# A decoder's first two stages: when queries and keys are signalled, where two norms stand, and four extra products

## The edit

TensorE raises a new semaphore, `a_qk`, after the queries' and keys' products, ahead of the values' products; `heads` and ScalarE's query step wait for it. The norms of groups 2 and 3 move from the head of rounds 0 and 1 to a place behind the maxima (VectorE) and the exponentials (ScalarE) of that round. The load of groups 2 and 3 of X gets a semaphore of its own, and the waits for the small weights (VectorE, GpSimd, TensorE) no longer include it. In round -1 of stage two TensorE makes two products that nothing reads ahead of the first queries and two behind the first keys.

```diff
@@ p1_vector
             def heads(g):
-                v.wait_ge(s("a_qkv"), g + 1)
+                v.wait_ge(s("a_qk"), g + 1)
                 v.tensor_scalar(kT[0:HS, 0, 0:G * T], PS[0:HS, 3, 0:G * T], a_bqk[:, 1:2], None,
                                 ALU.add).then_inc(s("a_k"), 1)
+                v.wait_ge(s("a_qkv"), g + 1)
                 v.tensor_tensor(p1v[g % 2], PO[0:T, 0, 0:G * HS].rearrange("p (j h) -> p j h", j=G),
                                 bcast(a_bv[:], 1, G), ALU.add).then_inc(s("a_v"), 1)
...
             norm_in(1)
-            v.wait_ge(s("ld_a"), 16 * 4)
+            v.wait_ge(s("ld_a"), 16 * 3)
             for g in range(NG + 1):
-                if g < 2:
-                    norm_in(g + 2)
                 if ours(g - 2):
                     residual(g - 2)
                     norm_out(g - 2)
...
                 if ours(g):
                     maxima(g)
+                if g < 2:
+                    if g == 0:
+                        v.wait_ge(s("ld_x2"), 16)
+                    norm_in(g + 2)
                 if ours(g - 2):
                     shift_out(g - 2)
@@ p1_scalar
             for g in range(NG + 1):
-                if g < 2:
-                    norm_in(g + 2)
...
                 if ours(g):
-                    act.wait_ge(s("a_qkv"), g + 1)
+                    act.wait_ge(s("a_qk"), g + 1)
                     act.activation(qT[0:HS, 0, 0:G * T], PS[0:HS, 2, 0:G * T], ACT.Identity, scale=HS ** -0.5,
                                    bias=a_bqs[:]).then_inc(s("a_q"), 1)
...
                     last.then_inc(s("a_probs"), 1)
+                if g < 2:
+                    norm_in(g + 2)
@@ p1_tensor, projections
-                        pe.matmul(PS[0:HS, 2 + i, 0:G * T], a_wqk[:, k, i, :], xnT[:, k, :],
-                                  start=k == 0, stop=k == KD - 1)
+                        last = pe.matmul(PS[0:HS, 2 + i, 0:G * T], a_wqk[:, k, i, :], xnT[:, k, :],
+                                         start=k == 0, stop=k == KD - 1)
+                last.then_inc(s("a_qk"), 1)
@@ p2_tensor
+            def spare(n):
+
+                for i in range(n):
+                    pe.matmul(PS[0:96, i % 2, 0:NK * T], ident[:, 0:96], x_w[:, i % 2, 0:NK * T], start=True, stop=True)
+
             def body(r, par):
+                first = isinstance(r, int) and r == -1
...
                     weighted(r - 1, 1 - par, 1, 0)
+                if first:
+                    spare(2)
                 if has(r + 1):
                     at_least(pe, "x_xnT", r + 2)
                     at_least(pe, "x_oTc", r - 1)
...
                     keys(r + 1, 1 - par, 0)
+                if first:
+                    spare(2)
@@ sync engine
-                sp.dma_start(X[:, 2 * G:B, :], a["x"][2 * G:B].rearrange("b t d -> t b d")).then_inc(s("ld_a"), 16)
+                sp.dma_start(X[:, 2 * G:B, :], a["x"][2 * G:B].rearrange("b t d -> t b d")).then_inc(s("ld_x2"), 16)
@@ gpsimd
-            gp.wait_ge(s("ld_a"), 16 * 4)
+            gp.wait_ge(s("ld_a"), 16 * 3)
```

More of the change, by code:

```diff
@@ L480, in p1_tensor @@
                     if g == 1:
-                        pe.wait_ge(s("ld_a"), 16 * 4)
+                        pe.wait_ge(s("ld_a"), 16 * 3)
                     output(g - 1)
```

## What the kernel has to compute

```python
def _layernorm(x, axis=-1, eps=1e-05):
    m = jnp.mean(x, axis=axis, keepdims=True)
    v = jnp.var(x, axis=axis, keepdims=True)
    return (x - m) / jnp.sqrt(v + eps)
...
    def _L0_attn_ref(x, wq, bq, wk, bk, wv, bv, wo, bo):
        ...
        q = x @ wq + bq
        k = x @ wk + bk
        v = x @ wv + bv
        scale = 1.0 / math.sqrt(H)
        w = jnp.einsum('bqh,bkh->bqk', q, k) * scale
        ...
        w = w + mask
        w = jax.nn.softmax(w, axis=-1)
        z = jnp.einsum('bqk,bkh->bqh', w, v)
        z = z @ wo + bo
        return z
...
    x = x + _L0_attn_ref(_layernorm(x, axis=-1), L0_attn_wq, ...)
    x = x + _L0_xattn_ref(_layernorm(x, axis=-1), ctx_1024, ...)
    x = x + _L0_ffn_ref(_layernorm(x, axis=-1), ...)
    x = x + _L1_attn_ref(_layernorm(x, axis=-1), ...)
    x = x + _L1_xattn_ref(_layernorm(x, axis=-1), ctx_1024, ...)
    x = x + _L1_ffn_ref(_layernorm(x, axis=-1), ...)
    return x
```

## Where the time went without the edit

| what | value |
|---|---|
| time, median of 3 runs | 1120.93 us (1120.67 to 1121.18) |
| the profiled execution's own time | 1119.33 us |
| its span, first to last instruction | 1117.5 us |
| TensorE (PE) busy | 1061.7 us, 95% |
| VectorE (DVE) busy | 694.4 us, 62% |
| ScalarE (ACT) busy | 569.3 us, 51% |
| GpSimd (POOL) busy | 437.3 us, 39% |
| chain that ended last, by engine | PE 78%, DVE 15%, ACT 3%, issue 2%, DMA 1% |
| granted TensorE clock, whole span | 0.997 |
| granted clock and PE busy, 9 to 19 us | 1.00, 8.76 us |
| granted clock and PE busy, 19 to 31 us | 0.72, 7.80 us |
| granted clock and PE busy, 31 to 42 us | 1.00, 10.52 us |

### Its profile

How to read it: one execution, slowest core, us unless ns; L and a number is a source line. 1 busy time by engine, 2 the same in 40 slices (tenths; PEclk the granted TensorE clock), 3 DMA queues, 4 the chain that set the end, 5 groups by cost and what they waited for, 6 DMA issues and landing times.

```text
span 1117.5 us, 30331 instructions
## 1 busy us (share of the span) xinstructions
PE 1061.7 (95%) x12222; PEld 754.6 (68%) x12222; DVE 694.4 (62%) x1714; ACT 569.3 (51%) x1031; POOL 437.3 (39%) x362
## 2 busy tenths in 40 slices
PE   4989999999999999899999999989999999989998
PEld 2556777777777777676656666666666666656665
DVE  5456666666666666437657777744555555578887
ACT  2454566656566665532234555546666666632221
POOL 5579999999999995111000000001111111000000
PEclk9999999999999999999999999999999999999999
DMA  7413122121212202100000000001000002000000
GB/s 206 136 71 105 53 91 91 52 89 64 90 60 80 89 14 79 35 12 1 1 1 2 2 0 0 1 15 30 28 27 27 16 25 71 19 5 1 24 15 29
DMA packets 25968, 49.04 MB, mean 44 GB/s; under 512 B 8775, under 2 KB 17668, under 8 KB 23348
## 3 DMA queue, kind: packets, MB, share of 16 engines
q1 hardware_dynamic: 22868, 27.02, 8.2%
q0 software_dynamic: 3040, 21.17, 5.2%
HBM read 44.51 MB, written 1.84 MB: 41 GB/s over the span
## 4 chain that ended last, share of the span: by engine, by line
PE 78%; DVE 15%; ACT 3%; issue 2%; DMA 1%; SPq 0%; ACTq 0%; POOL 0%; POOLq 0%; DVEq 0%
PE PS L573 8%; PE PS L566 5%; PE PO L590 5%; PE PS L1490 4%; PE PT L604 4%; PE PO L1507 4%; PE PO L986 3%; PE PT L1528 3%; PE PS L964 3%; PE PT L622 3%; PE PO L1547 3%; PE PT L1240 2%; PE PO L1541 2%; DVE prob L814 2%; PE PO L596 2%
## 5 line engine op out<-in xcount | busy, mean ns | idle before, releaser
L814 DVE TENSOR_REDUCE prob<-PS 112x2 f32<-112x224 f32 (+1 forms) x256 | 158.5, 662 | 101.6 <-PE PS L573 94.3
L736 ACT ACTIVATE big<-PS 125x896 f32<-125x896 f32 x128 | 117.7, 919 | 117.8 <-PE PS L573 117.8
L566 PE MATMUL PS<-big,qm 32*112 32x487 f32 x512 | 137.3, 611 | 10.8 <-DVE prob L814 6.7
L573 PE MATMUL PS<-qm,big 32*125 32x112 f32 (+1 forms) x2048 | 140.9, 276 | 0.4 <-issue 0.4
L573 PEld LDWEIGHTS PS<-qm,big 32*125 32x125 f32 (+1 forms) x2048 | 118.4, 180 | 1.8 <-issue 1.7
L229 POOL TENSOR_TENSOR tick_g<-tick_g 1x1 f32<-1x1 f32 x36 | 6.7, 187 | 263.3 <-PE PO L1303 144.9
L1710 POOL TENSOR_TENSOR qm<-qT,pmask 128x224 f32<-128x224 f32 x32 | 17.9, 560 | 223.0 <-DVE qT L1376 223.0
L1622 ACT ACTIVATE big<-PS 125x1792 f32<-125x1792 f32 x48 | 79.5, 1657 | 29.1 <-PE PS L1490 29.1
L566 PEld LDWEIGHTS PS<-big,qm 32*112 32x112 f32 x512 | 35.5, 169 | 49.7 <-issue 33.4
L2010 POOL TENSOR_TENSOR m_raw<-f_up,f_down 128x1024 f32<-128x1024 f32 x20 | 59.2, 3004 | 6.0 <-DVE PO L324 6.0
L2010 POOL TENSOR_TENSOR m_raw<-m_raw,f_coef 128x1024 f32<-128x1024 f32 x20 | 60.1, 3003 | 0.0
(11 more groups left out here) (337 smaller groups left out, 2524.4 us busy)
## 6 DMA issues: line engine op xcount, KB each, us to landing
ctxT<-in_ctx SPq DMA_DIRECT2D x32, 375.0 KB, 3.0
f_down<-in_L_ffn_up_weights POOLq DMA_DIRECT2D x5, 1024.0 KB, 5.0
f_coef<-in_L_ffn_up_weights POOLq DMA_DIRECT2D x5, 1024.0 KB, 5.1
f_down<-in_L_ffn_down_weights POOLq DMA_DIRECT2D x5, 1024.0 KB, 5.0
f_coef<-in_L_ffn_down_weights POOLq DMA_DIRECT2D x5, 1024.0 KB, 5.1
f_up<-in_L_ffn_W_exp SPq DMA_DIRECT2D x1, 1024.0 KB, 6.5
f_turned<-in_L_ffn_W_con SPq DMA_DIRECT2D x1, 1024.0 KB, 5.3
X<-in_x SPq DMA_DIRECT2D x2, 448.0 KB, 4.3
```

Of the source, the lines that this page charges most:

```text
L566: last = pe.matmul(PS[0:T, g, 0:T + TC], q[rows, m, e, :], k[rows, m, e, :], start=True, stop=True)
L573: last = pe.matmul(PS[0:n, g, t * T:(t + 1) * T], ko[rows, m, e, lo:lo + n], qo[rows, m, e, :], start=True, stop=True)
L736: act.activation(prob2[:, e, g:g + 2, :, :].rearrange("p r c q -> p r (c q)"), PS[0:KT, g:g + 2, 0:NB2 * T], ACT.Exp).then_inc(s("x_probs" ...
L814: last = v.tensor_reduce(nm2[:, m, e, g:g + 2, 16 * (1 - e) + part], PS[0:T, g:g + 2, lo:hi], AX.X, ALU.max, negate=True)
```

## Timing with the edit

The kernel needs nearly the same time, 0.44% less.

The changed kernel takes 1115.14 us (median of 19 runs, 1113.23 to 1121.55) against 1120.93 us (median of 19 runs, 1119.67 to 1132.25); the ratio is 0.9956, with a 95% interval of 0.9937 to 0.9975. It is faster by 0.25 to 0.63%. The profiled execution took 1113.57 us.

What follows compares the result with a forecast made beforehand. The prediction took TensorE (95% busy) to bound the kernel. Its terms, 3.2 + 0.9 + 1.5 − 1.3 − 0.9 = 3.4 us less in the likeliest clock case, gave 1117.9 us, between 1115.6 and 1119.9.

Steps and rivals of the forecast that it cites:

- the term for the clock: Second burst of queries' and keys' products: without the idle stretch the clock rises to 2.4 GHz earlier, 0 to 2.8 us, likeliest 1.5.
- Scores of group 0 about 3.2 us sooner: First group: queries and keys ready before the values' products end at 18.86, so scores start near 18.95 instead of 22.19.
- 0.9 us from the short waits in groups 1 and 3: Groups 1 and 3 each lose TensorE's wait of 0.48 us before the scores, together 0.9 us.
- Group 2 loses 1.3 us: Group 2: values' products wait for group 0's later residual, keys follow the norm; scores start 1.3 us later, not 0.5 earlier.
- The forecast's way to the other side: Clock stays low as before, late residual holds groups 2 and 3 (3 us); with spares near 1121.5 us; chance of slower 0.05.
- The spare products of stage two cost 0.9 us: Ahead of stage two's first queries and scores: spares fill gaps of 0.55 and 0.91 us; of 2.5 us about 0.9 on path.

## Looking back

### Why the prediction was right in its direction and short in its size

Forecast were 1117.9 us (1115.6 to 1119.9) and a faster kernel with a chance of 0.58; measured are 1115.14 us, 0.46 us under the low bound, and by the ratio 0.9956 of 1120.93 us 1116.0. The way and its causes were right; the sum was too small, mainly in the term for the clock.

The main cause is one idle stretch of TensorE. In the kernel before, the scores of group 0 waited 3.33 us for keys that VectorE made only behind the norm of group 2. The changed order starts them 3.06 us sooner, and, as the idleness is gone, the granted clock stays at 2.4 GHz, where before it stood near 0.50 from 23 to 30 us; that brings another 2.7 us by group 1. With the stretch filled by seven products that nothing reads, and the scores as late as before, group 1's values' products started 2.76 us sooner and the kernel took 1118.5 us instead of 1120.8: so much the clock alone gives, with nothing else changed. With the signal alone, and the norm left ahead of the keys, the long wait (4.15 us) and the low clock stayed and the kernel took 1120.4 us instead of 1121.1: the signal is not what pays. The norm's new place and the separate semaphore of X's second load were run only together. The second may have a share of its own: in the kernel before, the scaling of that norm took 3.52 us beside a GpSimd addition which waited for that load, and 1.38 us where no GpSimd work ran beside it, so some 2 of the 3.33 us of waiting came from this meeting (an estimate from these two durations).

Point by point:

- *Scores of group 0 about 3.2 us sooner, as the keys are ready early.* 3.06 us. Right.
- *0.9 us from the short waits in groups 1 and 3.* 0.63 us each, 1.26 in all: the wait itself was 0.48 us (0.96 for two), and without it the product that opens the scores also starts 0.15 us before the turning ahead of it has ended. A little too small.
- *Without the idle stretch the clock gives 0 to 2.8 us, likeliest 1.5.* This is the term that was mis-sized. The two traces give 0.33 us in the scores' products of group 0 (1.36 to 1.03), 0.76 in turning group 1 (1.75 to 0.99) and 1.64 in the second burst (4.86 to 3.22): 2.73 us, the top of the range. The clock rose in the first group, and groups 0 and 1 had no wait of more than 1.1 us left; a middle value stood for an outcome that, in the ten kept traces, is either no low stretch here or one of 6.8 us and more.
- *Group 2 loses 1.3 us, as the residual of group 0 comes behind group 3's norm.* The mechanism is there: the values' products wait for the residual. From the output product of group 0 to the scores of group 2 it takes 8.34 us (30.61 to 38.95), against 7.71 before: 0.63 us lost in the profiled execution, with a norm's scaling of 1.38 us instead of the 1.77 that it took before. In an execution that came to this point 1.2 us sooner, the scaling (from 32.23) met a GpSimd addition (30.96 to 33.31) and took 2.20 us, TensorE's wait was 1.61, and 1.45 us were lost.
- *What that wait does to the clock* was not in the sum. In 11 of 31 executions of the changed kernel the time is 1121.1 to 1121.6 us, that of the kernel before, and the mean clock 0.992; the one of them with a trace shows the clock falling after this wait and staying at 0.50 up to about 52 us. With two products that nothing reads in the wait none of 10 executions did so (median 1113.4 us); with the wait lengthened to 2.8 us by two fills ahead of the residual nine of 11 lost the clock (1122.4 us). The forecast's way to the other side named the late residual and 1121.5 us and so came near the time of these executions, but by another way: it had the clock staying low from the start, where in fact it rises as hoped and falls again.
- *The spare products of stage two cost 0.9 us: 2.5 us less two gaps of 0.55 and 0.91 us.* That difference is 1.04, not 0.9; measured are 0.46 us in the traces from the first turned input to the first scores (4.25 to 4.71), and about 0.3 us at the lowest level with them left out. The pair ahead of the first queries cost 0.42 us (from the turned input to the queries 1.33 us instead of 0.91), the pair behind the keys 0.04, where the gap took it whole. They hold no clock up in the first stage: without them the kernel took 1113.3 us, and seven of ten executions had a mean clock of 1.000.

With the measured terms, 3.06 + 2.73 + 1.26 - 0.63 - 0.46 = 5.96 us; the traces have 6.01 at the first scores of stage two, and 5.8 of it reach the end of the span. Almost nothing was given back in the later stages. A wait of 2.29 us for ScalarE near 980 us, which all ten traces have, is followed in some executions by a second low stretch, which lengthens the eight products behind it from 2.63 to up to 4.33 us; these 1.7 us separate the two lower levels of time (1113.4 and 1115.1 us), and they fit the two levels of the kernel before (1119.4 and 1121.2 us).

The Trainium skill, "TensorE: Matmul & The Clock Gate", in Part 1, lists two states of TensorE's clock, 1.2 GHz after idleness and 2.4 GHz after sustained work. The traces agree: the granted clock reads 0.50 or 1.00 but for slices in which it changes, and it fell after 3.33 us of idleness, though also after waits of 2.26 and 1.61 us.

What stays open is what decides in which executions the wait in group 2 costs the clock. In three traces of the changed order the wait is the longer, the sooner TensorE comes to it: a first burst of queries' and keys' products of 6.10, 5.65 and 4.77 us went with waits of 0.79, 1.07 and 1.61 us, and only the last was followed by the low clock. Why that first burst varies, and whether a longer wait is all that it takes, was not tested.

### What to carry to other kernels

An idle stretch of TensorE has two prices, its own length and the clock of the work behind it; here 3.1 us of the one brought 2.7 of the other, so here the term for the clock belonged in the sum whole, not halved. Moving work out of one engine's way puts it in another's: the norm that left the keys' path came to stand before the residual, and that wait of 0.8 to 1.6 us cost a third of the executions all that the change had gained. Where times come in levels, compare the mean granted clock of each execution first, then get a trace from each level. Two products that nothing reads, placed in group 2's wait, kept all of 10 executions off the high level, while four placed in stage two cost 0.3 us at like clock. A median can mislead here: that of the filled kernel (1113.4 us) lies under that of the changed kernel (1115.1) also because six of its ten executions lack the late low stretch, which was not shown to come from the filling.

### What the runs showed of the hardware

- In an execution of the changed kernel that took 1121.4 us, a wait of TensorE of 1.61 us between bursts was followed by a clock of 1.2 GHz; waits of 0.79 and 1.07 us at the same place, in two other traces of that order of work, were not. The low spell (0.50 from 39 to 52 us) lasted eight times as long as the wait, with TensorE busy throughout.
- The fall can come late. In five traces the clock of the first stage fell between about the moment at which TensorE went back to work and 2.5 us after it; the low spells lasted 6.8 to 13.6 us.
- The view of the granted clock does not show the low clock at the start. In the trace of before it reads 1.00 from 11 to 17 us, yet there the weight loads of the first burst of queries' and keys' products follow each other 0.75 us apart up to 16.2 us, and 0.38 us apart in later bursts of the same products. The first clock record of that trace stands near 16.2 us, a rise. The Trainium skill warns in "TensorE: Matmul & The Clock Gate", Part 1, in its note on trace caveats, that the recorded clock events are not fully reliable; here the durations decide.
- The first burst took 4.57 to 6.10 us over ten traces of the same eight instructions, starting within 11.5 to 11.9 us. The Trainium skill, "TensorE: Matmul & The Clock Gate", Part 1, says that the activity monitor runs freely and does not start anew with a kernel, so that the point of the rise varies, by ±500 ns. These traces show that it varies, not why, and more widely: in six of them the first recorded rise stands at 14.4 to 16.2 us.
- VectorE's scaling of a norm (four instructions on 112x256 f32) took 1.38 us with no GpSimd work beside it and 3.5 us beside a GpSimd addition on 112x1024 f32. The two rows of before, for group 2:

```profile
15.50 4.65 POOL L331 TENSOR_TENSOR X<-X,a_bo 112x1024 f32<-112x1024 f32 x2 [11.32 <-DMA X<-in_x]
17.94 3.52 DVE L249 TENSOR_SCALAR xnall<-X,n_meanvar,n_rstd 112x256 f32<-112x256 f32 x4 [0.67 <-ACT n_rstd L341]
```

  The first of the four instructions took 2.36 us and ended at 20.30, just behind the addition (20.15). Wherever the addition was under way when the scaling began, the scaling ended 1.1 to 1.3 us after it: in the profiled execution of after at group 1 (3.12 us, where nobody waited for it), and in group 3 of the execution that lost its clock (2.20 us). Beside small GpSimd additions on other tensors it took 1.5 to 1.8 us.
